# Four score banks and value products two slots behind, in the first chunk of a differential attention

### What is the reference?

```python
scores = jnp.einsum('bhqd,bhkd->bhqk', q, k)          # 16 maps of head dimension 32
scores = jnp.where(causal[None, None], scores, -jnp.inf)
attn = jax.nn.softmax(scores.astype(jnp.float32), axis=-1)
attn = attn.reshape(B, H, 2, T, T)
attn = attn[:, :, 0] - lam * attn[:, :, 1]
out = jnp.einsum('bhqk,bhkd->bhqd', attn, v)          # v has 64 elements per head
out = layernorm(out) * (1.0 - LAMBDA_INIT)
out = jnp.transpose(out, (0, 2, 1, 3)).reshape(B, T, C)
return out @ Wproj.T
```

### Which lines change?

The scores of the first chunk (units 0 to 63, two per slot) rotate through banks 2 to 5, those of the second still through 4 and 5. A score of the first chunk now waits for the exponential four units back. The value product of the first chunk comes two slots behind the scores, that of the second chunk one slot behind as before. The steps behind a pair move back by one slot for pairs 0 to 7 (pair 7's last two by one as well).

```diff
-HEAD_LAGS = ((0, 2, 4, 5, 6), (0, 1, 2, 2, 3))
+HEAD_LAGS = ((1, 3, 5, 6, 7), (1, 2, 3, 3, 4), (0, 1, 2, 2, 3))
+VALUE_LAGS = (2, 1)
...
+        UNITS = 2 * keys_before(HEADS)
+
         def s_ps(unit):
-            return bank[:, 4 + unit % 2]
+            return bank[:, 2 + unit % 4 if unit < UNITS else 4 + unit % 2]
...
         def ended(n, step):
 
-            return [p for p in range(PAIRS) if keys_before(p + 1) + HEAD_LAGS[p >= HEADS - 1][step] == n]
+            return [p for p in range(PAIRS) if keys_before(p + 1) + HEAD_LAGS[(p >= HEADS - 1) + (p >= HEADS)][step] == n]
...
-                reached(pe, expd, n - 1)
+                reached(pe, expd, n - 3 if n < UNITS else n - 1)
...
             def values(n):
 
-                p, j = attend_at(n - 1)
-                if 0 <= n - 1 and p < PAIRS:
-                    multiply(p, j)
+                for c, lag in enumerate(VALUE_LAGS):
+                    p, j = attend_at(n - lag)
+                    if n >= lag and p < PAIRS and p // HEADS == c:
+                        multiply(p, j)
                 for p in ended(n, TURN_OUT):
                     turn_out(p)
```

### Where does the old version spend its time?

One profiled execution on the slowest core, in us unless ns is written; L12 is line 12 of the kernel. 1 busy time (PEld: TensorE's weight loads), 2 busy tenths in 40 slices (PEclk: granted clock), 3 DMA queues, 4 the chain that ended last, 5 costly groups with the idle time before them and its releaser, 6 DMA issues.

```text
span 493.3 us, 6180 instructions; the slowest of 8 cores (483.7 to 493.3 us)
## 1 busy us (share of the span) xinstructions
PE 428.2 (87%) x2113; PEld 191.0 (39%) x2113; DVE 303.7 (62%) x578; ACT 185.4 (38%) x362; POOL 146.0 (30%) x188
## 2 busy tenths in 40 slices
PE   1879998896999999998999899998966979999623
PEld 0334444352433333433344444433323545455210
DVE  3669889976467635153545836657454564565994
ACT  3354443255656556433423433624521232112000
POOL 2016445348266612021022022212202320130223
PEclk9987888886888889999899999999976999999875
DMA  7829533088696523213003003030003000000001
GB/s 210 275 61 263 131 91 106 0 178 207 143 194 178 134 61 83 56 32 86 0 1 64 1 24 63 1 86 0 23 1 106 1 0 1 1 1 0 1 21 64
DMA packets 34175, 36.39 MB, mean 74 GB/s; under 512 B 5472, under 2 KB 23904, under 8 KB 34144
## 3 DMA queue, kind: packets, MB, share of 16 engines
q1 hardware_dynamic: 34144, 36.00, 28.7%
HBM read 29.69 MB, written 6.29 MB: 73 GB/s over the span
## 4 chain that ended last, share of the span: by engine, by line
PE 55%; DVE 22%; issue 7%; ACT 6%; POOL 5%; DMA 3%; SPq 2%; POOLq 0%; ACTq 0%; DVEq 0%
PE bank L639 12%; PE bank L677 10%; PE bank L689 8%; PE bank L705 8%; PE bank L623 6%; PE bank L668 3%; ACT attend_sb L836 2%; DVE small L1135 2%; PE bank L646 2%; DMA attend_sb<-qk_scratch 2%; SPq L471 2%; POOL shared L1342 1%; POOL shared L1349 1%; PE bank L696 1%; PE bank L625 1%
## 5 line engine op out<-in xcount | busy, mean ns | idle before, releaser
L836 ACT ACTIVATE attend_sb<-bank 128x512 f32<-128x512 f32 (+1 forms) x192 | 84.1, 491 | 123.2 <-PE bank L625 73.1
L639 PE MATMUL bank<-attend_sb,v_all 128*64 128x512 f32 (+3 forms) x384 | 89.7, 549 | 0.0
L623 PE MATMUL bank<-attend_sb 128*128 128x512 f16 (+1 forms) x192 | 56.4, 349 | 6.1 <-DMA attend_sb<-qk_scratch 5.0
L553 PE MATMUL bank<-shared 128*128 128x512 f16 x192 | 53.5, 446 | 3.0 <-DVE shared L996 3.0
L1364 POOL TENSOR_TENSOR small<-small,eps 128x1 f32<-128x1 f32 x32 | 6.6, 207 | 136.1 <-DVE small L1137 136.1
L623 PEld LDWEIGHTS bank<-attend_sb 128*128 128x128 f16 x192 | 18.5, 100 | 47.3 <-ACT attend_sb L836 31.4
L1354 POOL TENSOR_TENSOR head_fac<-head_var,half 128x4 f32<-128x4 f32 x16 | 16.7, 1042 | 63.2 <-DVE head_var L1095 62.2
L553 PEld LDWEIGHTS bank<-shared 128*128 128x128 f16 x192 | 21.1, 111 | 31.9 <-issue 25.3
L689 PE MATMUL bank<-shared 128*128 128x512 f16 x144 | 32.1, 379 | 0.2 <-DVE shared L1129 0.2
L705 PE MATMUL bank<-shared 128*128 128x512 f16 x144 | 32.1, 379 | 0.0
L1129 DVE TENSOR_TENSOR shared<-bank,shared 128x512 f16<-128x512 f32 x18 | 12.3, 683 | 29.7 <-ACT shared L860 29.7
(11 more groups left out here) (179 smaller groups left out, 731.3 us busy)
## 6 DMA issues: line engine op xcount, KB each, us to landing
attend_sb<-qk_scratch SPq DMA_DIRECT2D x160, 64.0 KB, 2.4
shared<-in_ctx SPq DMA_DIRECT2D x16, 256.0 KB, 6.2
qk_scratch<-shared SPq DMA_DIRECT2D x16, 256.0 KB, 3.6
shared<-in_x SPq DMA_DIRECT2D x14, 256.0 KB, 3.7
attend_sb<-in_L_xattn_W_t SPq DMA_DIRECT2D x4, 512.0 KB, 7.3
shared<-in_ctx_t SPq DMA_DIRECT2D x8, 256.0 KB, 6.6
out<-shared SPq DMA_DIRECT2D x6, 256.0 KB, 2.1
attend_sb<-in_L_attn_Wq_t SPq DMA_DIRECT2D x2, 512.0 KB, 7.1
```

The lines of the kernel that those rows point to most:

```text
L553: last = pe.matmul(dst, xnT[:, slot, a_, c], w_qkv[n][:, b_, c], start=(c == 0 and (a_, b_) == (0, 0)), stop=(c == KC - 1 and a_ == 1))
L623: last = pe.matmul(s_ps(n)[:, q0:CHUNK], key, qk[:, 0, m, q0:CHUNK], start=True, stop=not diagonal(p, j))
L639: last = pe.matmul(o_ps(p)[m * VD:(m + 1) * VD, q0:CHUNK], v_all[:, j, h * VD:(h + 1) * VD], probs_of(p, j, m), start=(j == 0), stop=(j == ...
L836: act.activation(probs_of(p, j, m), s_ps(n)[:, span(p, j):CHUNK], ACT.Exp, scale=MAP_SCALE).then_inc(expd, 1)
```

### How long did it take before?

| what | us |
|---|---|
| median of 3 runs | 500.75 (497.64 to 501.65) |
| the profiled execution | 495.12 |
| its span, on the slowest core (core 2) | 493.3 |
| spans of the eight cores | 483.7 to 493.3 |
| TensorE busy, core 2 | 428.2 (87%) |
| VectorE busy | 303.7 (62%) |
| ScalarE busy | 185.4 (38%) |
| GpSimd busy | 146.0 (30%) |
| mean granted TensorE clock, cores 2 and 3 | 0.893 |
| mean granted TensorE clock, cores 0, 1, 4 to 7 | 0.935 to 0.943 |

### What was expected?

TensorE was taken to bound the first chunk. Pair waits (1.4 to 3.5 us) plus first slots (0.8), 2.2 to 4.3 us, less 0.2 to 0.5 at a load, net about 3: 500.75 to 497.5 us, range 492.5 to 502.5.

### Faster or slower?

The edit cost 1.4% of the run time.

The changed kernel takes 504.28 us (median of 15 runs, 500.75 to 522.19) against 497.64 us for the kernel before (15 runs beside it). The ratio is 1.0139, with a 95% interval of 1.0101 to 1.0177. It is 1.4% slower; the forecast was a small gain, and the time lies outside its range. The medians are over all runs; the ratio leaves out those in which the cores of one die had a lower clock and took longer, as happens with either kernel.

A forecast was written before the change was run, and what follows sets the result against it.

The forecast's parts named there:

- TensorE bounds the stretch, so only its gaps count.: First chunk, 126 to 164 us: TensorE busy 37.60 and 35.67 of 38 us, so only its waits for exponentials can be regained.
- Everything behind it runs in the same order.: Behind the second chunk's first load: order unchanged and start earlier, so the rest of the gain should reach the end.
- What the four banks give a pair: Wait after the 512-wide slot: 0.2 us per pair at clock 0.81 (1.4 for seven), 0.5 at full clock (3.5).
- the mask product: After the 512-wide slot: done at 158.51, some 0.07 us after the exponentials; the next score's weights start at 158.79.
- the forecast's 0.8 us for the first two slots: Start of the first chunk: the first two slots' own wait, 0.74 us at the weights, worth about 0.8 us.
- the first load of the second chunk: Issued from 162.92 after pair 6's scores, lands 7.1 us later; pair 7's saving is lost there, 0.2 to 0.5 us.
- The way to a slower end that the forecast named: First chunk: denser TensorE work brings clock 0.81 to more cores, up to 6 us, about 505 us; slower by over 1%: 0.12.

### Why was the prediction wrong?

**The main cause.** The change moved the steps behind each pair one slot later, and with that VectorE's combination of the two maps into the slot in which VectorE first waits for GpSimd's high half of the context values. (That is part of another stream, the preparation of the context for the cross-attention: GpSimd makes the f16 high half of a tile, VectorE the low half behind it.) Low half, combination, head variance, GpSimd's power and GpSimd's next high half then follow one another in one closed round of 7.3 us per pair, on all eight cores, and TensorE's next value products wait for the combination. Before, the pace was 5.63 us per pair on cores at full clock and 6.33 us on cores at 0.81, both set by TensorE. Making only this move in the kernel before cost 1.58% (0.8 to 2.4%; 506.47 us against 498.06 us); undoing only this move in the changed kernel gave 496.14 us, 0.44% below the kernel before. With nothing undone, but the context's preparation moved one slot later too, the round was 5.54 us again and the time 498.36 us. From the first score to the second chunk, the median core took 51 us before and 57 us after. From there to the end it took some 2.5 us more (323.5 and 326.0 us): the round's backlog reaches into the second chunk, where on core 3 a value product at 178.13 us still waits 2.37 us for the combination. In all the change cost 6.6 us where a gain of about 3 us was forecast (from 500.75 us, the median of 3 runs; 15 runs give 497.64 us).

**"TensorE bounds the stretch, so only its gaps count."** True of the kernel before (35.23 to 37.68 of 38 us busy on the eight cores) and the step that failed for the one after (30.07 to 35.13 of 38). The forecast looked for a limit on TensorE and ScalarE only and put nothing in its sum for VectorE and GpSimd, whose busy times (24 to 29 and 20 to 25 us of 38) look like slack. They were not: GpSimd's round with VectorE took 5.54 us of the 5.63 us that TensorE took, so there was 0.1 us of slack per pair at full clock, although GpSimd itself waited 1.40 us in each round.

**"Everything behind it runs in the same order."** The forecast said this of what follows the first chunk, and looked at no other engine's order inside it. It was wrong. TensorE's order changed as the diff says, but on VectorE the diff changed the order against another stream, the context preparation, which it does not mention. The order could be read from the program before any run: the combination of pair p moved from slot 4p+6 to 4p+7, and the low half of tile u of the context values stands at slot 4u+3, ahead of the combination where both fall into one slot (u = p+1).

**What the four banks give a pair.** The forecast was 0.2 us at clock 0.81 and 0.5 us at full clock. Measured 0.22 us (6.33 to 6.11) and 0.44 us (5.64 to 5.20), once the round is open. This term was right, though one of its readings was not in its row: the mask product that the forecast took as done after 0.07 us has 0.24 us there, an end that is modelled. The gain belongs to the four banks and the later value product together, as no run separates them. No run isolates the forecast's 0.8 us for the first two slots. That the VectorE and GpSimd round hides the gain was a theory of mine afterwards, and it fell: with GpSimd's high half of the keys moved to ScalarE the pair still took 5.64 us with two banks and 5.20 us with four.

**Where a gain is lost to loads.** The forecast put this loss at the first load of the second chunk, at 0.2 to 0.5 us. With only the steps behind the pairs put back, most of it came at pair 4, whose load the forecast did not look at: on core 3 TensorE waited 4.20 us for its queries and keys and went on at a granted clock of 0.50 for 6 us. All eight cores of that trace waited there, for 2.15 to 5.30 us. At the second chunk's load the wait was 1.95 to 3.69 us, against 1.06 to 2.04 us on the full-clock cores before. Of the 3.1 us that seven pairs save at full clock, nothing was left: from the first score to the second chunk this trace has 50.6 to 55.2 us (median 53.8), the kernel before 50.3 to 55.7 us (median 51.1). The Trainium skill, page "TensorE: Matmul & The Clock Gate", section "Loop structure matters more than you think", says that a long wait for DMA before a product lets the array's clock drop. The trace agrees: on core 3 the drop comes within the wait, between 143.5 and 144 us, with TensorE idle since about 140 us.

**The way to a slower end that the forecast named.** It was denser TensorE work at a lower clock, at about 505 us. The time is close, by luck; the mechanism is another. With the four banks and only the steps put back, the kernel was faster than the one before, and in its trace no core had a mean clock below 0.927 (two had 0.893 before). With the later slots alone, on two banks, it was as slow as the changed kernel, although TensorE was less busy than before (29.72 us of 38 on its core 0 at full clock, against 35.67 us on core 6 before).

What stays open: the interval of the gain with the steps put back is wide (0.1 to 0.8%), and as its trace shows no shorter stretch, where the gain arises is not shown. That pair 4's load is late because the context loads and the stores of the last tiles share the DMA engines with it (their busy share was 0.83 to 1.15 around the wait) is read from the trace and was not tried. The wait is not the four banks' alone: with two banks and the keys' high half on ScalarE four cores waited there as well, for 0.40 to 2.34 us.

### What carries over to other kernels?

Where engines run several streams in one program order, a lag is a position against every other stream: before shifting one, list for each engine what stands before and behind the moved step in its new slot, and close the rounds that run through two engines. Add such a round up and compare it with the pace of the bounding engine; here a busy share of about 60% hid a round that was 98% of the pace (5.54 of 5.63 us). If only one engine's order is to change, leave the other engines' lags where they are, or move all streams that are tied to them.

The Trainium skill advises, in "Perfetto Trace Analysis", section "Identifying Performance Opportunities", to find the most-contended engine by occupancy and then what blocks it at its gaps. In the trace before, that leads to TensorE (87% busy), which did set the pace. In the trace after, TensorE's gaps name the combination (8.7 us), and the next step back, VectorE's wait of 19.3 us, leads to GpSimd.

### What did the hardware show?

- With only the steps behind the pairs put back, TensorE of core 3 was idle from about 140 to 144.25 us, waiting for a load. The granted clock fell to 0.50 before the wait ended and was 1.00 again from 150.5 us on. A wait of 4.2 us cost about 7 us (12.25 us for a pair of 5.20).
- In the changed kernel VectorE's low half of the context values (128x512, f32 to f16) took 1.17 us when it started 0.06 us behind GpSimd's next high half, and the low half of the keys 0.75 us while GpSimd was idle. That is 0.4 us of each 7.3 us. The Trainium skill, "Perfetto Trace Analysis", section "Optimizing Scalar/DVE Operations", says that GpSimd and VectorE share a read port of SBUF. That would fit, but no run tried it, and overlap alone is not enough: on core 2 of the kernel before the same half took 0.75 us at 158.57 us, with GpSimd at work since 157.68 us.
